# Layer 5 to attention by pairs of token tiles, and q copied ahead of k for head 0

### What does this kernel compute?

```python
# 4 samples x 120000 points; six strided convolutions with group normalisation and gelu
for (cw, cb, gw, gb), (_, _, s) in zip(conv_params, CONV_LAYERS):
    h = _block(h, cw, cb, gw, gb, s)              # 128 channels, 32 groups; layer 5 leaves 749 tokens
h = einsum('bfc,ec->bfe', transpose(h), pw) + pb  # embedding, D = 192
h = h + attention(layernorm(h))                   # 12 heads of 64, causal
h = h + ffn(layernorm(h))                         # 8 experts, the best one of each token, FF = 768

# attention
q = einsum('bqd,hdm->bqhm', x, W_Q) + b_Q         # k and v likewise
scores = where(causal, einsum('bqhm,bkhm->bhqk', q, k) / 8, -100000.0)
z = einsum('bhqk,bkhm->bqhm', softmax(scores), v)
attn_out = einsum('bqhm,hmd->bqd', z, W_O) + b_O
```

### Which lines change?

- The gelu of layer 5 writes the first 258 tokens in one instruction and the other 492 in a second. The embedding is made in three jobs of two tiles; the first waits for the first gelu.
- Each pair of tiles has its own statistics, variance and power on GpSimd.
- ScalarE makes the fp16 high part straight from h, as scale times h plus a bias that VectorE makes from the mean and the power. VectorE still makes the normalised tokens in fp32 and subtracts the high part for the low part, pair by pair; its two casts are gone. The high parts lie side by side in memory, so one instruction of ScalarE writes all 192 columns of a tile.
- The transposes of the high part wait for the high parts alone, those of the low part for all.
- For every pair of heads, head 0's two copies of q are issued when q is split, and its two copies of k when k is split; before, all four were issued when k was split, q and k in turn. Head 1's copies are all issued as before, q's two now ahead of k's.
- One more job in the tower leaves one padding job less at the end of a sample.

```diff
@@ -78,7 +82,7 @@
             jobs.append(("conv", (layer, r, cut), (ACT_ENGINE,)))
             r += sum(cut)
         jobs.append(("group", (layer,), (DVE_ENGINE,)))
-    jobs += [("embed", (0,), (DVE_ENGINE,)), ("embed", (1,), (DVE_ENGINE,))]
+    jobs += [("embed", (p,), (DVE_ENGINE,)) for p in range(LN_PARTS)]
     jobs += [("xtr", (0,), (DVE_ENGINE,)), ("xtr", (1,), (ACT_ENGINE,)), ("xtr", (2,), (DVE_ENGINE,))]
 
     jobs += [("q", (), (ACT_ENGINE,)), ("k", (), (ACT_ENGINE,)), ("v", (), (ACT_ENGINE,))]
...
@@ -408,7 +415,11 @@
         h = take(TT * D).rearrange("p (t d) -> p t d", d=D)
         xn = take(TT * D).rearrange("p (t d) -> p t d", d=D)
 
-        xn_parts = take(TT * D).bitcast(fp16).rearrange("p (t a d) -> p t a d", t=TT, a=3)
+
+        xn_parts = take(TT * D).bitcast(fp16).rearrange("p (t n) -> p t n", t=TT)
+        xn_hi = xn_parts[:, :, 0:D]
+        xn_lo = [xn_parts[:, :, 2 * D - 128:2 * D], xn_parts[:, :, D:D + D1]]
+        xn_operand = [xn_parts[:, :, 0:128], xn_lo[0], xn_parts[:, :, 128:128 + 2 * D1]]
         xt_parts = take(3 * TOK // 2).bitcast(fp16).rearrange("p (a t) -> p a t", a=3)
         xnt0 = take(TT * 128)
...
@@ -576,17 +587,21 @@
             def stack_heads(phase, b, pr=None):
 
 
-                wait(sp, "parts_ready", phase, 1, b, pr)
                 for hh in range(2):
                     if hh == 1 and phase == PAIR:
 
                         wait(sp, "ps_full", phase, job_index(phase, "s", (STEPS - 1,)) + 1, b, pr)
                     rows = slice(DH * hh, DH * hh + DH)
+                    halves = [slice(DH * part, DH * part + DH) for part in range(2)]
+                    if hh == 0:
+                        wait(sp, "q_split", phase, 1, b, pr)
                     for part in range(2):
-                        half = slice(DH * part, DH * part + DH)
-                        sp.dma_start(q_stack[half, hh, :], q_parts[rows, part, :]
+                        sp.dma_start(q_stack[halves[part], hh, :], q_parts[rows, part, :]
                                      ).then_inc(S[f"head{hh}_stacked"], 16)
-                        sp.dma_start(k_stack[half, hh, :, :], k_parts[rows, :, :]
+                    if hh == 0:
+                        wait(sp, "parts_ready", phase, 1, b, pr)
+                    for part in range(2):
+                        sp.dma_start(k_stack[halves[part], hh, :, :], k_parts[rows, :, :]
                                      ).then_inc(S[f"head{hh}_stacked"], 16)
 
...
@@ -765,7 +780,7 @@
                     g.tensor_tensor(parts[:, 0, :], full, once, ALU.mult).then_inc(S[f"{kind}_high"], 1)
                     wait(pool, f"{kind}_high", PAIR, 1, b, pr)
                     last = g.tensor_tensor(parts[:, 1, :], full, parts[:, 0, :], ALU.subtract)
-                last.then_inc(S["parts_ready"], 1)
+                    last.then_inc(S["q_split" if kind == "q" else "parts_ready"], 1)
 
             pool.wait_ge(S["x_split"], 1)
             load_samples(0)
@@ -777,15 +792,17 @@
                 load_samples((b + 1) & (BATCH - 1))
                 for n in range(1, CONV_LAYERS):
                     group_rstd(TOWER, n, b)
-                for phase, k in ((TOWER, CONV_LAYERS), (POST, 1)):
-                    wait(pool, "var_ready", phase, k, b)
-                    g.tensor_tensor(lnr[:, :], lnv[:, :], neg_half[:, 0:TT], ALU.pow
+                for p in range(LN_PARTS):
+                    two = slice(2 * p, 2 * p + 2)
+                    wait(pool, "var_ready", TOWER, CONV_LAYERS + p, b)
+                    g.tensor_tensor(lnr[:, two], lnv[:, two], neg_half[:, two], ALU.pow
                                     ).then_inc(S["rstd_ready"], 1)
-                    if phase == TOWER:
-                        split_weights(TOWER, b)
-                        with pool.Fori(0, PAIRS - 1) as pr:
-                            split_next(b, pr)
-                            split_weights(PAIR, b, pr)
+                split_weights(TOWER, b)
+                with pool.Fori(0, PAIRS - 1) as pr:
+                    split_next(b, pr)
+                    split_weights(PAIR, b, pr)
+                wait(pool, "var_ready", POST, 1, b)
+                g.tensor_tensor(lnr[:, :], lnv[:, :], neg_half[:, 0:TT], ALU.pow).then_inc(S["rstd_ready"], 1)
                 group_rstd(POST, 2, b)
...
@@ -874,8 +891,12 @@
                     src = ys[layer][:, r * PITCH:(r + rows) * PITCH]
                     dst = src
                     if layer == 5:
-                        src = src.rearrange("p (r c) -> p r c", c=PITCH)[:, :, 0:COLS]
-                        dst = h5t.rearrange("p (c r) -> p r c", r=rows)
+                        all_rows = src.rearrange("p (r c) -> p r c", c=PITCH)
+                        tokens = h5t.rearrange("p (c r) -> p r c", r=rows)
+                        a.activation(tokens[:, :, 0:EARLY_COLS], all_rows[:, :, 0:EARLY_COLS],
+                                     ACT.Gelu_apprx_tanh, bias=affine[:, 1:2], scale=affine[:, 0:1]
+                                     ).then_inc(S["norm_done"], 1)
+                        src, dst = all_rows[:, :, EARLY_COLS:COLS], tokens[:, :, EARLY_COLS:COLS]
                     a.activation(dst, src, ACT.Gelu_apprx_tanh, bias=affine[:, 1:2], scale=affine[:, 0:1]
...
@@ -973,6 +994,13 @@
                         if layer == 5:
                             normalise(5, b)
                             layer = None
+                            for p in range(LN_PARTS):
+                                wait(act, "ln_scaled", TOWER, p + 1, b)
+                                for i in (2 * p, 2 * p + 1):
+                                    m = tile_rows(i)
+                                    last = a.activation(xn_hi[0:m, i, :], h[0:m, i, :], ACT.Identity,
+                                                        bias=lnb[0:m, i:i + 1], scale=lnr[0:m, i:i + 1])
+                                last.then_inc(S["xn_high"], 1)
                         wait(act, "ps_full", TOWER, n + 1, b)
                         a.activation(xt_parts[:, args[0], :], bank(g, 0).bitcast(fp16)[:, 0:TOK], ACT.Copy
...
@@ -1099,7 +1127,26 @@
                     last = v.bn_stats(bn[0:m, i, :], h[0:m, i, :])
                 return last
 
-            def layernorm(meanwhile=None):
+            def token_vars(tiles):
+
+                step(token_stats(tiles))
+                carry_wait()
+                for i in tiles:
+                    m = tile_rows(i)
+                    last = v.bn_aggr(lnmv[0:m, i, :], bn[0:m, i, :])
+                step(last)
+                some = slice(tiles[0], tiles[-1] + 1)
+                v.tensor_scalar(lnv[:, some], lnmv[:, some, 1], EPS, None, ALU.add).then_inc(S["var_ready"], 1)
+
+            def token_norms(tiles):
+
+                for i in tiles:
+                    m = tile_rows(i)
+                    last = v.tensor_scalar(xn[0:m, i, :], h[0:m, i, :], lnmv[0:m, i, 0:1], lnr[0:m, i:i + 1],
+                                           ALU.subtract, ALU.mult)
+                return last
+
+            def final_layernorm(meanwhile):
 
                 step(token_stats(range(4, TT)))
                 carry_wait()
@@ -1108,24 +1155,30 @@
                     last = v.bn_aggr(lnmv[0:m, i, :], bn[0:m, i, :])
                 step(last)
                 v.tensor_scalar(lnv[:, :], lnmv[:, :, 1], EPS, None, ALU.add).then_inc(S["var_ready"], 1)
-                if meanwhile is not None:
-                    meanwhile()
-
-                wait(dve, "rstd_ready", state["phase"], CONV_LAYERS if state["phase"] == TOWER else 1, state["b"])
-                for i in range(TT):
-                    m = tile_rows(i)
-                    last = v.tensor_scalar(xn[0:m, i, :], h[0:m, i, :], lnmv[0:m, i, 0:1], lnr[0:m, i:i + 1],
-                                           ALU.subtract, ALU.mult)
-                if state["phase"] == TOWER:
-
-                    step(last)
-                    v.tensor_copy(xn_parts[:, :, 0, :], xn[:, :, 0:128])
-                    v.tensor_copy(xn_parts[:, :, 2, 0:D1], xn[:, :, 128:D]).then_inc(S["xn_high"], 1)
-                    wait(dve, "xn_high", TOWER, 1, state["b"])
-                    v.tensor_tensor(xn_parts[:, :, 1, :], xn[:, :, 0:128], xn_parts[:, :, 0, :], ALU.subtract)
-                    last = v.tensor_tensor(xn_parts[:, :, 2, D1:128], xn[:, :, 128:D], xn_parts[:, :, 2, 0:D1],
-                                           ALU.subtract)
-                last.then_inc(S["xn_ready"], 1)
+                meanwhile()
+                wait(dve, "rstd_ready", POST, 1, state["b"])
+                token_norms(range(TT)).then_inc(S["xn_ready"], 1)
+
+            def scaled_part(p, b):
+
+                two = slice(2 * p, 2 * p + 2)
+                wait(dve, "rstd_ready", TOWER, CONV_LAYERS + p, b)
+                v.scalar_tensor_tensor(out=lnb[:, two], in0=lnmv[:, two, 0], scalar=-1.0, in1=lnr[:, two],
```

(75 more changed lines are left out.)

### What does the profiler show before the change?

One profiled execution on the slowest core, in us unless ns is written; L12 is line 12 of the kernel. 1 busy time (PEld: TensorE's weight loads), 2 busy tenths in 40 slices (PEclk: granted clock), 3 DMA queues, 4 the chain that ended last, 5 costly groups with the idle time before them and its releaser, 6 DMA issues.

```text
span 1815.3 us, 32241 instructions
## 1 busy us (share of the span) xinstructions
PE 1464.7 (81%) x10013; PEld 1019.8 (56%) x10014; DVE 1034.3 (57%) x2346; ACT 754.8 (42%) x1456; POOL 348.8 (19%) x390
## 2 busy tenths in 40 slices
PE   4975699998864899989747999898559999159997
PEld 3433477784433677753325777743347778137775
DVE  5987445558884445578964545598744546212221
ACT  2654355525642455435624555265435552012231
POOL 2000134300001334100002333000013331512111
PEclk7987699998986999989878999899769999579999
DMA  4300121210000221110002121100024332621110
GB/s 104 112 1 1 35 60 43 59 36 12 1 1 5 64 59 43 35 38 1 1 1 59 44 59 43 39 1 1 1 57 108 85 86 69 209 56 47 48 50 17
DMA packets 105852, 81.31 MB, mean 45 GB/s; under 512 B 57842, under 2 KB 96267, under 8 KB 105747
## 3 DMA queue, kind: packets, MB, share of 16 engines
q1 hardware_dynamic: 99988, 70.65, 15.5%
q0 software_dynamic: 5760, 9.36, 1.7%
HBM read 34.66 MB, written 18.38 MB: 29 GB/s over the span
## 4 chain that ended last, share of the span: by engine, by line
issue 50%; PE 30%; POOL 7%; DMA 4%; SPq 3%; DVE 3%; ACT 2%; POOLq 0%; DVEq 0%; ACTq 0%
PE ps L1649 5%; PE ps L1591 5%; PE ps L1802 4%; DMA arena<-arena 3%; PE ps L1635 3%; PE ps L1623 3%; PE ps L1782 2%; PE ps L1783 2%; POOL arena L765 2%; PE ps L1598 1%; POOL slot_scratch L824 1%; POOL arena L767 1%; SPq L587 1%; ACT arena L911 1%; PE ps L1790 1%
## 5 line engine op out<-in xcount | busy, mean ns | idle before, releaser
L1695 PE MATMUL ps<-arena,cwt 128*128 128x504 f16 (+2 forms) x1776 | 396.3, 387 | 62.1 <-DVE arena L1154 61.8
L1695 PEld LDWEIGHTS ps<-arena,cwt 128*128 128x128 f16 x1776 | 181.1, 104 | 268.3 <-DVE arena L1154 69.2
L1176 DVE TENSOR_REDUCE nmax<-ps 128x1 f32<-128x128 f32 (+5 forms) x288 | 176.9, 614 | 195.7 <-PE ps L1626 195.7
L1649 PE MATMUL ps<-arena 128*128 128x64 f32 (+2 forms) x2016 | 260.1, 269 | 9.1 <-DVE arena L1184 5.0
L1649 PEld LDWEIGHTS ps<-arena 128*128 128x128 f32 (+2 forms) x2016 | 241.9, 189 | 26.0 <-issue 17.8
L1156 DVE TENSOR_TENSOR arena<-arena 128x1008 f16<-128x1008 f32 (+4 forms) x200 | 227.0, 1135 | 6.9
L1184 DVE COPY arena<-ps 128x512 f32<-128x512 f32 (+4 forms) x288 | 156.1, 542 | 85.8 <-PE ps L1635 81.4
L893 ACT ACTIVATE arena<-ps,nmax 128x128 f32<-128x128 f32 (+5 forms) x288 | 180.8, 628 | 44.1 <-DVE nmax L1176 43.3
L1623 PE MATMUL ps<-arena 128*128 128x512 f16 (+6 forms) x780 | 164.6, 314 | 42.4 <-DMA arena<-arena 21.5
L1635 PE MATMUL ps<-ident,arena 128*128 128x128 f32 (+2 forms) x1008 | 165.8, 282 | 10.6 <-ACT arena L934 5.7
L950 ACT ACTIVATE arena<-ps 128x1008 f32<-128x1008 f32 (+1 forms) x112 | 96.3, 867 | 179.4 <-PE ps L1695 179.4
(11 more groups left out here) (249 smaller groups left out, 2060.5 us busy)
## 6 DMA issues: line engine op xcount, KB each, us to landing
arena<-arena SPq DMA_DIRECT2D x96, 187.5 KB, 3.0
arena<-arena SPq DMA_DIRECT2D x96, 93.8 KB, 2.6
slot_scratch<-empty_slot SPq DMA_DIRECT2D x1, 5775.0 KB, 19.1
arena<-in_L_ffn_w SPq DMA_DIRECT2D x8, 576.0 KB
arena<-in_L_ffn_w SPq DMA_DIRECT2D x8, 384.0 KB
arena<-slot_scratch SPq DMA_DIRECT2D x31, 96.5 KB, 1.9
arena<-slot_scratch SPq DMA_DIRECT2D x31, 96.0 KB, 2.0
xa<-in_x POOLq DMA_DIRECT2D x5, 468.8 KB, 4.3
```

The costliest lines, as they stand in the source:

```text
L1176: v.reduce_max(nmax[0:m, k_:k_ + 1], slot(g)[0:m, 0:128 * i + m], AX.X, negate=True).then_inc(S["smax_done"], 1)
L1649: last = t.matmul(slot(g)[0:m, Z_AT:Z_AT + DH], probt[k % 2][0:kk, c, 0:m], vt[0:kk, c, DH * hh:DH * hh + DH], start=c == 0, stop=c == i)
L1695: last = t.matmul(bank(g, k)[:, 0:c * PITCH].rearrange("p (r c) -> p r c", c=PITCH), cwt[layer][:, w, tap, :], parts[x][:, f:f + 2 * c - 1 ...
```

### How long did it take before?

| | |
|---|---|
| time, median of 3 runs | 1816.24 us (1814.69 to 1819.27) |
| profiled execution, its own time | 1816.93 us |
| profiled execution, its span | 1815.3 us |
| TensorE matmuls busy | 1464.7 us, 81% |
| VectorE busy | 1034.3 us, 57% |
| ScalarE busy | 754.8 us, 42% |
| GpSimd busy | 348.8 us, 19% |
| mean granted TensorE clock | 0.892 of full speed |

### What happened to the run time?

The edit saved 1.5% of the run time.

The changed kernel takes 1789.09 us (1788.03 to 1791.92, 4 runs) against 1815.92 us before (1814.69 to 1819.27, 4 runs): 26.8 us less, ratio 0.9852, 95% interval 0.9834 to 0.987. The profiled execution's span is 1790.3 us, 25.0 us under that of before.

A forecast was written before the change was run, and what follows sets the result against it. It took a chain of single-buffer steps, mostly VectorE's, with TensorE idle, as binding through the copies, once per sample. Savings of 11 + 5 + 6 = 22 us, some given back, made 20 us less: 1796 us, range 1787 to 1807.

The forecast's parts named there:

- the forecast's sum: Whole kernel: 11 us before the first projection, 5 at the tower's copies and 6 in the pair loop, 22 us saved.
- The chain by pairs of tiles: Gelu to first projection: low parts done at about 195.5, projection some 2.8 us earlier, 11 us over 4 samples.
- The forecast's way to a slower kernel: Gelu to projection: powers and high parts hold VectorE 1.34 us per pair, small operations double; about 1822 us; slower given 0.02.
- The tower's copies: Before the first stacked scores: q's copies sent earlier, last k copy 1.2 us earlier, 5 us over 4 samples.
- The pair loop's copies: Loop over pairs of heads: copy waits of 0.43 us in each of 20 pairs mostly removed, about 6 us.
- The give-back: No place named: some of the 22 us given back by neighbouring waits and a low granted clock, leaving 20 us.

### Why was the prediction right, and where its terms were off?

The forecast was 1796 us (1787 to 1807), 20 us less, faster at 0.93; measured were 1789.09 us, 26.8 us less. The main cause of the gain is that TensorE waits less in two places. In the loop over pairs of heads it no longer waits for the DMA copies of head 0's q and k, 0.65 us in each of 20 pairs, 13 us. Between gelu and first projection of each sample the chain takes 14.20 us for 17.27, 12 us over four samples. With the copies' order changed alone the kernel took 1804.4 us, with the pairs of tiles alone 1807.8, and the kernel before 1817.8 in the same session.

That the time lies inside the range is partly luck. In the stretches where the change acts it saves 33 to 34 us, not the 22 of the forecast's sum; a loss to the granted clock, in a stage that the forecast did not look at, brought the gain back to 26.8. Without that loss of 6.4 us the time would have been about 1783 us; with the idle time that leads to it filled, the changed kernel took 1778.8 us. Both lie under the range.

- **The chain by pairs of tiles, forecast 2.8 us per sample, measured 3.1.** Right in mechanism, and in size only by a slip. After the change VectorE started 2.6 us after the gelu's start for 4.7 before, finished the low parts after 12.0 us for 14.5, and the tail to the projection took 2.2 us for 2.8. The forecast's own terms do not make its figure: VectorE starting 2.3 us earlier, 0.9 us of casts and 1.45 us of waiting for the power gone, less 1.6 us of added small operations, put the low parts at about 194.5 and the saving, with a tail 0.7 us shorter, at 3.7 us; it wrote 195.5 and 2.8. Measured against these terms, VectorE started 2.1 us earlier, the added work came to 2.0 us and the tail was 0.6 us shorter, which leaves 3.07. The gelu's first part took 0.84 us for the 0.65 forecast. GpSimd's three powers of 0.7 us ran beside VectorE's work. The forecast's way to a slower kernel, that each power holds VectorE up, did not come about: no row of VectorE in this stretch shows a wait for a power.
- **The tower's copies (q sent ahead of k before the first stacked scores), forecast 1.2 us per sample, measured 1.15 to 1.3 and 0.7 to 0.8 more behind them.** The wait was right; what it does to the clock was left out. TensorE idled 2.1 us before the stacked scores instead of 3.2. In both kernels the clock was at 1.2 GHz when they started, but it came back to 2.4 GHz 3 us later after the change and 5 us later before. Windows of the kernel before, from the start of the stacked scores; columns are the window, its length, busy time and instructions of PE, PEld, DVE, ACT and POOL, the granted clock as a share of 2.4 GHz, DMA share and GB/s:

```profile
213.78:218.78 5.00, 5.00 (x24) 4.07 (x24) 2.93 (x8) 2.03 (x6) 0.00 (x0) 0.50 0.56 124
219.00:221.00 2.00, 2.00 (x17) 1.55 (x17) 0.72 (x3) 0.88 (x3) 0.00 (x0) 0.99 0.29 66
```

and of the kernel after:

```profile
211.46:214.46 3.00, 3.00 (x14) 2.46 (x15) 1.38 (x4) 0.56 (x2) 1.12 (x2) 0.50 0.60 147
214.46:216.46 2.00, 1.89 (x17) 1.55 (x15) 1.87 (x6) 1.43 (x4) 0.00 (x0) 0.99 0.31 70
```

- **The pair loop's copies, forecast 0.3 of 0.43 us per pair, measured 0.65.** This is the term that was mis-sized, 6 us for 13. It was taken from the idle time that the trace shows before the scores. That idle time begins at the end that the profile gives the output product ahead. The distance from start to start does not use that end. TensorE around the copies' wait, before:

```profile
237.21 1.37 PE L1649 MATMUL ps<-arena 128*110 128x64 f32 x12
239.07 0.29 PE L1623 MATMUL ps<-arena 128*128 128x128 f16 x2 [0.49 <-DMA arena<-arena]
```

and after:

```profile
234.18 1.37 PE L1714 MATMUL ps<-arena 128*110 128x64 f32 x12
235.39 0.28 PE L1688 MATMUL ps<-arena 128*128 128x128 f16 x2
```

  From 237.21 to 239.07 are 1.86 us, from 234.18 to 235.39 are 1.21; the difference is 0.65 us where the row says 0.49 idle. The missing 0.16 us is there because, without the wait, the scores start 0.16 us ahead of the end that the profile gives the product (234.18 and 1.37 make 235.55). The Trainium skill, in "Perfetto Trace Analysis", section on the Tensor Engine Instruction, says that TensorE's end times are estimated by the profiler, not observed; the 0.65 against 0.49 here agrees. That the copies are the cause is shown by putting their order back in the pair loop alone: the period of a pair went from 28.45 to 29.03 us in all 20.
- **The give-back, forecast 2 us in passing, measured 6 us net.** The forecast named "a low granted clock" without a place. The place is the output projection, 180 us behind the chain. TensorE is idle for 1.1 us ahead of it in both kernels. Before, the clock stayed at 2.4 GHz; after, it fell to 1.2 GHz about 0.4 us into the projection and stayed there for some 3 us, in all four samples. First 4 us of the projection, same columns, before and after (14 matmuls for 24):

```profile
384.23:388.23 4.00, 4.00 (x24) 4.00 (x25) 3.96 (x11) 0.00 (x0) 0.00 (x0) 1.00 0.02 4
```

```profile
377.96:381.96 4.00, 4.00 (x14) 4.00 (x15) 3.97 (x11) 0.00 (x0) 0.00 (x0) 0.57 0.02 4
```

  The stretch up to the next first convolution took 32.9 us for 31.3, 1.6 us in each sample. All of it is the fall: up to the first matmul of the gate it is 23.27 us for 21.59, and from there to the next gelu 155.9 us in both. The first matmul of the gate before, after, and after with the idle time filled, where the projection starts at 384.23, 377.96 and 377.06:

```profile
405.82 0.39 PE L1751 MATMUL ps<-gw,arena 128*128 128x8 f32 x2
```

```profile
401.23 0.39 PE L1817 MATMUL ps<-gw,arena 128*128 128x8 f32 x2
```

```profile
398.65 0.39 PE L1819 MATMUL ps<-gw,arena 128*128 128x8 f32 x2
```

  That the idle microsecond is needed for the fall is shown by filling it: ten unread transposes in it kept the clock up, the gate came after 21.59 us again, and the kernel took 1778.8 us. This is more than the 1.7 us per sample of the fall: the clock's next fall came 2.7 us into the gate instead of 1.0, the low clock then lasted 10.2 us instead of 13.7 (71.7 in both in the last sample), and from the gate to the next gelu it took 154.4 us for 155.9. In the kernel before, where the clock did not fall, they changed nothing (ratio 1.0006). That the gap alone is not enough is shown too: with the copies put back in the pair loop alone the gap was there, the clock stayed at 1.00, and the kernel took 1793.2 us although each of its 20 pairs took 0.6 us longer. The Trainium skill, in "TensorE: Matmul & The Clock Gate", Part 1, says that the clock follows recent activity and that the chip's look at it runs freely, not in step with the kernel. By that rule a kernel whose stages shift by a few microseconds meets it elsewhere; the runs here agree, with the same gap and two outcomes.

  The traces also show what goes with each outcome. The clock's next fall, at the gate, serves as a mark of where the output projection lies against the clock's changes. Times in us, all samples:

| kernel | idle before the projection | clock fell in its first 4 us | next fall, after its start | projection to next gelu | sample to sample |
|---|---|---|---|---|---|
| before | 1.1 | no | 22.5 to 22.8 | 177.5 | 378.7 to 378.9 |
| the change | 1.1 | yes | 24.3 to 24.4 | 179.1 to 179.2 | 372.0 to 372.1 |
| copies' order alone | 1.1 | yes | 24.4 to 24.5 | 179.3 | 375.5 to 375.6 |
| pairs of tiles alone | 1.1 | no | 22.9 to 23.0 | 177.9 | 375.3 to 375.5 |
| the change, pair loop's copies put back | 1.1 | no | 24.8 to 25.0 | 176.1 to 176.4 | 371.9 to 372.2 |
| the change, idle time filled | 0 | no | 24.2 to 24.4 | 176.0 | 368.7 to 368.8 |
| before, idle time filled | 0 | no | 22.7 to 22.8 | 177.5 | 378.8 to 378.9 |

  With the gap, the clock fell in all eight samples with the next fall at 24.3 to 24.5 us, and in none of the twelve with it at 22.5 to 23.0 or 24.8 to 25.0. With the gap filled and the next fall at 24.2 to 24.4, it fell in none of four. So at the same place the gap decides, and with the same gap the outcome goes with the place. This sorts seven kernels; no run moved the place and nothing else. The stretch from the projection to the next gelu has the same work in all seven, but for one padding transpose ahead of an idle time of 3 us, and yet it varies by 3.3 us per sample with the clock, more than the chain of pairs of tiles saves. So the total of a run can mislead: the copies' order alone saved 5.0 us per sample where it acts and lost 1.8 of them here, and the whole took 13.4 us less; with the pair loop's copies put back, each pair lost 0.6 us and this stretch gave nearly all of it back.

The sum, over four samples: 12.3 for the chain, 8 for the tower's copies with the clock behind them, 13 for the pair loop, less 6.4 for the output projection, makes 27 us for 26.8 measured. In the profiled executions 2 us are missing from that (25.0): the way to the first gelu took 185.0 us for 183.1. It took 183.6 to 186.0 us in five further kernels, two of which had the old chain; what moves it stays open.

### What carries over to other kernels?

Size a wait of TensorE by the start-to-start distance of the instructions around it, and multiply by how often it occurs: 0.65 us in an inner loop was worth as much here as 3 us in an outer one. A copy that needs only half of the data should leave when that half is ready. Compare the granted clock by stage, also in stages that the change doesn't touch; a gap of 1.1 us on TensorE cost another 1.7 us per sample here in two kernels and nothing in three, and unread matmuls in it are a cheap trial. Judge an edit by the stretches that it changes, and read the total next to the clock in the others: here the untouched stretch alone moved by 3.3 us per sample.

### What was not expected of the hardware?

- The clock fell to 1.2 GHz after an idle time of 1.1 us on TensorE in two kernels (the changed one, and the copies' order alone) and stayed at 2.4 GHz after the same idle time in three (before, pairs of tiles alone, copies put back in the pair loop). Inside one kernel all four samples did the same. Which of the two happened went with where the output projection lay between the clock's other changes.
- The seven kernels have only four periods from sample to sample, 378.8, 375.5, 372.0 and 368.7 us, though what their edits save in their own stretches differs by other amounts; the clock in the untouched stretch makes up the rest. Why it does so this evenly was not tested.
- Ten 128x128 fp32 transposes took 1.26 us by the trace, delayed nothing, and were worth 10 us of 1789 in the changed kernel, and nothing in the kernel before.
